# Mode products in two halves of the channels, whole-slice loads of x and a row-ordered last pair of groups in an eight-core spectral convolution

## The chip, the cores and the metric

The kernel runs on the 8 cores of one Trainium2 chip. Each core computes 2 of the 16 images, and the cores exchange nothing. The metric is the device time of one launch in microseconds (us), that of the slowest core. A core has five engines with an instruction stream each: TensorE (PE in the profile; its weight loads are shown apart as PEld), VectorE (DVE), ScalarE (ACT), GpSimd (POOL) and SyncE (SP), which here only issues transfers. Engines wait for each other by semaphores.

## The reference

Two layers work on 16 images of 64 channels with 128 x 128 points. The first is a convolution in the Hartley domain, of which only 20 x 20 modes are kept:

```python
x_ht = dht_2d(x)
out_ht = zeros.at[:, :, :20, :20].set(compl_mul2d(x_ht[:, :, :20, :20], w1))
y = dht_2d(out_ht) / (H * W)
y = gaussian_smoothing_4d(y)
y = y * (abs(fftfreq(W)) <= 0.25)
```

`compl_mul2d` sums products of `x_ht`, of `w1` and of both with mirrored modes over the input channels. The smoothing goes over images, channels, rows and columns, so neighbouring images enter. The second layer, with `_bn` a normalization by stored means and variances, is

```python
out = _conv3x3(_bn(y, bn0), w1)
out = _prelu(_bn(out, bn1), prelu1_a)
out = _bn(_conv3x3(out, w2), bn2) + y
return _prelu(out, prelu2_a)
```

## The kernel before, in words

Everything is written by hand, in one order per engine; no scheduler moves anything. The order of the work is the order of the statements in each engine's function, and what may start when is told by semaphores.

**x, modes, mixing.** The smoothing over images is folded into the table of the first transform, so a core reads 10 images for its 2. x comes as 32 slices (`NX`) of 2 channels of all 10 images: 128 rows by 2560 elements, 1.31 MB. SyncE loads each slice as two halves (`X_PIECES`, L340) into a `ring` of five places (`XR`), after VectorE has done with the slice that lay there. ScalarE rounds each half to `x_hi` (L492), VectorE subtracts that from x to get the rest `x_lo` (L750), and TensorE multiplies the table with both: 20 products with `x_hi` (two parts of the table) and 10 with `x_lo` a slice (L1020, L1026), summed in one bank. ScalarE copies the sum out, TensorE transposes it (two matmuls on an identity, L1000, between the two sorts of products of the next slice), and VectorE's `take_turned` copies it to `tbuf`, which holds for each frequency one column for each image and channel (2 x 64 = 128). After the last slice, 40 mode matmuls (L1040; twice for 20 modes) use 128 columns of `tbuf` as weights and a stretch of `MODES_WIDE` = 92 columns of the table `f2_sb` as data, 41 of which are used; the table follows x in SyncE's queue. They fill two banks, first the outer modes, then the inner ones. ScalarE copies both to `hbuf`, GpSimd and VectorE each form half of the sums of mirrored modes `xx` (L302, L303, `sums_of_mirrored`), and TensorE mixes channels: 200 matmuls with the weights `wmix`, which come through the ring after x (L1057). ScalarE's `diff` (L516) and VectorE's `mixed` (L787) add the mirrored products. In this time GpSimd splits the weights of the convolutions into `w_hi` and `w_lo` (L439), which needs the square roots of the variances: VectorE's `variances` before the mirrored sums, ScalarE's root, VectorE's `refine_root` between them.

**The second layer.** Channel smoothing, the inverse transform and the first convolution follow, then for each image nine groups (`G`) of the second convolution, 18 in all, numbered 0 to 17 here. The convolution is done by columns in a transformed form: a group is four pairs of columns (`e`) over all 128 rows. For each step `j` ahead, GpSimd makes `v_f`, ScalarE rounds it to `v_hi`, VectorE makes the rest `v_lo` (L862, function `lo`, two groups ahead at most), and TensorE runs 24 products in three sorts (L1189) and some products with row functions that add the residual (L1214). ScalarE copies one bank to `m12` (L631), GpSimd forms sums and differences `pq`, VectorE adds (`sum2`, L880), applies the last PReLU (`final_sum`, L890), and ScalarE and VectorE scatter the result to its columns in `obuf` (L603, L916, `columns`). The last group reads columns that wrap round: VectorE copies two stretches kept from the start of image 1 (L980, L981) ahead of its last group:

```python
for g in range(1, G):
    if g == G - 2:
        dve.wait_ge(kept, 1)
        dve.tensor_copy(v_lo[:, VS], v_lo[:, VS + 1])
        dve.tensor_copy(v_hi[:, VS], v_hi[:, VS + 1]).then_inc(wrapped, 1)
    step(1, g, G)
columns(B - 1, G - 1)
```

`last_sums` does the last group's sum and PReLU in two halves by rows. Middle columns, which the mask makes zero of the first layer, are filled early. Stores are of 512 KB, 64 partitions by 16 rows of 128 (L326, `store_rows`); partitions 0 to 63 hold the upper half of the rows (t = 0), the others the lower (t = 1). Image 0 is stored when it is complete, image 1 after the scatter of group 17: t = 0 by SyncE, t = 1 by ScalarE, four each.

## Time and profile before

| what | value |
| --- | --- |
| median of 3 runs | 338.15 us (337.42 to 338.73) |
| time of the profiled execution | 336.84 us |
| its span on core 4, the slowest | 335.2 us (all cores: 332.7 to 335.2) |
| mean granted clock of TensorE | 0.970 (cores: 0.964 to 0.978) |
| busy: TensorE, weight loads | 292.5 us (87%), 279.5 us (83%) |
| busy: VectorE, ScalarE, GpSimd | 243.2 us (73%), 213.4 us (64%), 102.8 us (31%) |
| moved by transfers | 59.70 MB, mean 178 GB/s |

The span is the time from a core's first instruction to its last; the 1.6 us between it and the time of the execution lie around it. Two executions are not alike, so a sum is made against the profiled execution and then carried to the median. All rows below are of core 4. A busy TensorE needn't be at its peak: matmuls overlap, and the end of one is modelled.

### The profile page before, as it was taken

To read this page: it belongs to the slowest core of one execution; us is meant where nothing else is said; L and a number is where in the kernel's file an instruction comes from. 1 tells how busy PE (TensorE), PEld (TensorE's weight loads), DVE (VectorE), ACT (ScalarE), POOL (GpSimd) and SP (SyncE) were. 2 spreads that over 40 slices of the span, in tenths; PEclk is the share of its full clock that TensorE was granted. 3 is DMA by queue.
4 is the path that set the end of the run, shared out by engine and by line. 5 is a ranking of instruction groups with operands and counts; after the bars stand their busy time and mean duration, and the time that the engine had idled before them with its cause. 6 is when DMAs were issued, how large, how long until landed. Compare 5 with 4: busy or idle time off the path is not lost.

```text
span 334.2 us, 6931 instructions; the slowest of 8 cores (332.7 to 335.2 us)
## 1 busy us (share of the span) xinstructions
PE 290.9 (87%) x2328; PEld 279.5 (84%) x2328; DVE 242.3 (72%) x360; ACT 213.6 (64%) x314; POOL 102.8 (31%) x121
## 2 busy tenths in 40 slices
PE   0899999989999989999999999999999999968400
PEld 0789899989999979899999798999999999968400
DVE  0678788878889878656565348998886887999800
ACT  2667676667676767210025568798998999977500
POOL 8000000000000000022685038476555457783300
PEclk9999999999999999999999999999999999979955
DMA  6999999999999999998000000000000005960087
GB/s 175 333 330 342 342 339 335 310 326 331 348 337 339 336 295 334 334 335 282 15 2 2 1 0 2 2 0 4 2 0 2 0 2 127 223 157 0 1 247 255
DMA packets 13545, 59.69 MB, mean 179 GB/s; under 512 B 1740, under 2 KB 2504, under 8 KB 12488
## 3 DMA queue, kind: packets, MB, share of 16 engines
q1 hardware_dynamic: 13192, 57.16, 53.1%
q10 hardware_dynamic: 320, 2.10, 1.9%
q8 instruction: 19, 0.31, 0.4%
q14 instruction: 14, 0.11, 0.1%
HBM read 50.87 MB, written 8.39 MB: 177 GB/s over the span
## 4 chain that ended last, share of the span: by engine, by line
PE 43%; DMA 30%; DVE 8%; ACT 5%; issue 5%; POOL 3%; SPq 1%; DVEq 0%; ACTq 0%; POOLq 0%
DMA ring<-in_x_dram 30%; PE bank L1189 10%; PE bank L1057 7%; PE bank L1139 7%; PE bank L1175 3%; PE bank L1105 3%; PE bank L1020 3%; PE bank L1040 3%; DVE x_lo L750 3%; PE bank L1214 3%; ACT x_hi L492 2%; PE bank L1151 2%; DVE obuf L916 2%; PE bank L1026 1%; DVE mixed L787 1%
## 5 line engine op out<-in xcount | busy, mean ns | idle before, releaser
L750 DVE TENSOR_TENSOR x_lo<-ring,x_hi 128x1280 fp32r<-128x1280 f32 (+1 forms) x65 | 94.8, 1466 | 18.0 <-ACT x_hi L492 17.2
L492 ACT ACTIVATE x_hi<-ring 128x1280 fp32r<-128x1280 f32 (+1 forms) x65 | 81.8, 1259 | 39.6 <-DMA ring<-in_x_dram 39.0
L1020 PE MATMUL bank<-x_hi,fwd_split 128*80 128x256 f32 x640 | 85.6, 284 | 15.7 <-ACT x_hi L492 15.5
L1020 PEld LDWEIGHTS bank<-x_hi,fwd_split 128*80 128x80 f32 x640 | 77.1, 150 | 19.7 <-issue 19.6
L1189 PE MATMUL bank<-v_hi,w_hi 128*128 128x256 f32 x144 | 42.7, 296 | 5.1 <-POOL v_lo L462 3.0
L302 POOL TENSOR_TENSOR xx<-hbuf 64x40 f32<-64x40 f32 (+1 forms) x8 | 2.7, 337 | 140.3 <-ACT hbuf L503 137.4
L1026 PE MATMUL bank<-x_lo,fwd_split 128*80 128x256 f32 x320 | 44.3, 284 | 0.0
L1189 PE MATMUL bank<-v_hi,w_lo 128*128 128x256 f32 x144 | 40.8, 283 | 0.0
L1189 PE MATMUL bank<-v_lo,w_hi 128*128 128x256 f32 x144 | 40.7, 282 | 0.0
L603 ACT ACTIVATE obuf<-y,coef 64x256 f32<-64x256 f32 (+2 forms) x51 | 35.7, 701 | 4.2 <-DVE y L890 2.5
L1026 PEld LDWEIGHTS bank<-x_lo,fwd_split 128*80 128x80 f32 x320 | 37.3, 148 | 0.0
L1189 PEld LDWEIGHTS bank<-v_hi,w_hi 128*128 128x128 f32 x144 | 27.5, 191 | 6.1 <-issue 5.8
L386 POOL TENSOR_TENSOR v_f<-act_f 128x512 f32<-128x512 f32 x18 | 21.0, 1165 | 23.9 <-DVE act_f L847 23.9
L1189 PEld LDWEIGHTS bank<-v_lo,w_hi 128*128 128x128 f32 x144 | 27.7, 192 | 0.3
L396 POOL TENSOR_TENSOR pq<-m 128x256 f32<-128x256 f32 x18 | 16.9, 936 | 35.6 <-ACT m L631 31.4
L1189 PEld LDWEIGHTS bank<-v_hi,w_lo 128*128 128x128 f32 x144 | 27.6, 192 | 0.0
L862 DVE TENSOR_TENSOR v_lo<-v_f,v_hi 128x1024 fp32r<-128x1024 f32 x18 | 25.6, 1421 | 1.8 <-ACT v_hi L620 1.4
L847 DVE SCALAR_TENSOR_TENSOR act_f<-neg,coef,bank 128x512 f32<-128x512 f32 x18 | 13.4, 743 | 14.7 <-ACT neg L597 14.6
L1057 PE MATMUL bank<-xx,ring 128*128 128x112 f32 x200 | 22.5, 275 | 0.0
L1057 PEld LDWEIGHTS bank<-xx,ring 128*128 128x128 f32 x200 | 22.4, 192 | 0.0
L740 DVE COPY tbuf<-bank 128x160 f32<-128x160 f32 x32 | 14.4, 449 | 10.0 <-PE bank L1000 10.0
L620 ACT ACTIVATE v_hi<-v_f 128x1024 fp32r<-128x1024 f32 x18 | 19.1, 1061 | 2.3 <-PE bank L1214 1.6
(133 smaller groups left out, 506.8 us busy)
## 6 DMA issues: line engine op xcount, KB each, us to landing
ring<-in_x_dram SPq DMA_DIRECT2D x63, 640.0 KB, 16.5
ring<-in_wmix_dram SPq DMA_DIRECT2D x10, 640.0 KB, 19.1
out_dram<-obuf SPq DMA_DIRECT2D x12, 512.0 KB, 5.7
out_dram<-obuf ACTq DMA_DIRECT2D x4, 512.0 KB, 11.0
w_f<-in_wconv_dram SPq DMA_DIRECT2D x1, 768.0 KB
f_sb<-in_f2tab_dram SPq DMA_DIRECT2D x1, 487.0 KB, 18.5
ring<-in_x_dram SPq DMA_DIRECT2D x1, 384.0 KB, 17.2
prow_sb<-in_prow_dram SPq DMA_DIRECT2D x1, 320.0 KB, 17.8
```

The lines of the kernel that those rows point to most:

```text
L386: pool.tensor_tensor(v[:, :, 0:4:3, :], a[:, :, 0:N].rearrange("p e (h s) -> p e s h", s=2), a[:, :, 2:2 + N].rearrange("p e (h s) -> p e ...
L396: pool.tensor_tensor(pq[:, :, 0], m12[:, :, 0], m12[:, :, 1], ALU.add)
L492: act.activation(x_hi[:, n % 2, part], ring[:, n % XR, part], ACT.Copy).then_inc(x_hi_ready, 1)
L603: last = act.activation(dst, src, ACT.Copy, scale=sign)
L620: last = act.activation(v_hi[:, at:at + 4], v_f[:, (G * b + j) % AR], ACT.Copy)
L750: dve.tensor_tensor(x_lo[:, n % 2, part], ring[:, n % XR, part], x_hi[:, n % 2, part].bitcast(F32), ALU.subtract).then_inc(x_lo_ready, 1)
L862: last = dve.tensor_tensor(v_lo[:, at:at + 4], v_f[:, n % AR], v_hi[:, at:at + 4].bitcast(F32), ALU.subtract)
L1020: pe.matmul(full, fwd_split[:, t, i * NF:i * NF + BF], x_hi[:, n % 2, i * XW:(i + 1) * XW], start=i + t == 0, stop=False)
L1026: last = pe.matmul(full, fwd_split[:, 0, i * NF:i * NF + BF], x_lo[:, n % 2, i * XW:(i + 1) * XW], start=False, stop=i == BI - 1)
L1057: last = pe.matmul(flat[:, at:at + MIX_WIDE], ring[:, n % XR, m * 128:(m + 1) * 128], xx[cut][:, x_at:x_at + MIX_WIDE], start=True, stop=True)
L1139: last = pe.matmul(bank[:, z_bank(b, n), 0:12 * NP], w[:, 2 * kh + t, :], v[:, 12 * k + t:12 * k + t + 12, :], start=m == 0, stop=m == len ...
L1189: last = pe.matmul(halves[m], w[:, 2 * m + t, :], v[:, at:at + 4, m, :], start=t == 0 and k == 0 and m == ms[0], stop=t == 1 and k == 2 an ...
```

## The change

1. **Modes by channels.** `tbuf` is kept in two parts of 32 channels (`CH`) of both images. A mode matmul has 64 columns of weights and 48 of data, and there are 80 in place of 40. Those of the first part are done two modes at a time between slices 18 and 27 (`MODES_EARLY`), ahead of the products of the slice, and ScalarE copies them out in slices 23 and 29 (`EARLY_OUT`). Those of the second part follow x; ScalarE copies image 0, VectorE image 1. The variances move between VectorE's two mirrored sums, root and refinement behind them.
2. **The table.** A base of 64 KB is loaded ahead of x, and GpSimd makes the table by eight operations of 441 elements and a fill; the transfer of 487 KB after x is gone.
3. **x.** Slices 0 to 27 are loaded whole, by one transfer each; the last four (`HALVED`) come in halves as before. The pieces that ScalarE and VectorE work on stay as they were.
4. **Groups 16 and 17 by rows.** Together they cover eight `e`; now each does all eight for half of the rows of every image half (16 + 16 rows), with as many products of as many columns. Both then need the last `v_lo` and the wrapped copies, which move one step up. `last_sums` goes. When group 16 is scattered, SyncE stores the first half of image 1 (both t, four transfers); after group 17 it stores the rest of t = 0 and ScalarE the rest of t = 1, two each.

```diff
-MODES_WIDE, MIX_WIDE = 92, 112
+MODES_WIDE, MIX_WIDE = 48, 112
+HALVED = 4
+CH = C // 2
+MODES_EARLY = {n: (2 * (n - 18), 2 * (n - 18) + 1) for n in range(18, 28)}
+EARLY_OUT = {23: 0, 29: 1}
...
+                if n < NX - HALVED:
+                    if n >= XR:
+                        sp.wait_ge(x_lo_ready, XS * (n - XR) + XS)
+                    sp.dma_start(ring[:, n % XR, :], src).then_inc(x_in[n % XR], 16)
+                    return
...
+            sp.dma_start(f2_base[:, :, :], f2tab).then_inc(f2_in, 16)
             for n in range(NX):
                 load(n)
...
-            sp.dma_start(f2_sb[:, :], f2tab).then_inc(f2_in, 16)
...
             sp.wait_ge(last_mid_ready, FILL)
+            for written in cols_out:
+                sp.wait_ge(written, G * B - 1)
+            for part in range(FILL // 2):
+                for t in range(2):
+                    store_rows(sp, B - 1, t, slice(part * C // FILL, (part + 1) * C // FILL))
             sp.wait_ge(cols_out[0], G * B)
-            for part in range(FILL):
+            for part in range(FILL // 2, FILL):
                 store_rows(sp, B - 1, 0, slice(part * C // FILL, (part + 1) * C // FILL))
...
+            pool.tensor_tensor(f2_part[:, 0], sa, cw1, ALU.mult)
+            link(pool.tensor_tensor(f2_part[:, 1], ca, sw1, ALU.mult))
...
+                if n in EARLY_OUT:
+                    act.wait_ge(modes_full, EARLY_OUT[n] + 1)
+                    for b in range(B):
+                        for dst, src in modes_pieces(b, 0, EARLY_OUT[n]):
+                            last = act.activation(dst, src, ACT.Copy)
+                    last.then_inc(early_modes_out, 1)
             take_rows(NX - 1)
+            for cut in range(2):
+                act.wait_ge(modes_full, cut + 3)
+                for dst, src in modes_pieces(0, 1, cut):
+                    last = act.activation(dst, src, ACT.Copy)
+                last.then_inc(modes_out[0], 1)
             act.wait_ge(inv_ready, 1)
             act.activation(root[:, :], inv[:, :], ACT.Sqrt).then_inc(root_ready, 1)
...
-                if g == G - 2:
+                if g == G - 3:
                     dve.wait_ge(kept, 1)
...
+            def form_modes(part, ks):
+                for at_k in ks:
+                    cut = int(at_k >= len(OUTER_MODES))
+                    k = at_k - cut * len(OUTER_MODES)
+                    e = (OUTER_MODES, INNER_MODES)[cut][k]
+                    for f in range(2):
+                        at = (f * KE + e) * KE
+                        last = pe.matmul(bank[0:B * CH, MODES_BANK[cut], k * KE:k * KE + MODES_WIDE],
+                                         tbuf[:, f * K + e % K, part].rearrange("w b c -> w (b c)"),
+                                         f2_sb[:, at:at + MODES_WIDE], start=f == 0, stop=f == 1)
+                    if at_k in (len(OUTER_MODES) - 1, K - 1):
+                        last.then_inc(modes_full, 1)
             for n in range(NX):
+                if n in MODES_EARLY:
+                    if n == 18:
+                        pe.wait_ge(f2_made, 1)
+                        pe.wait_ge(rows_out, 16)
+                    form_modes(0, MODES_EARLY[n])
...
+            pe.wait_ge(early_modes_out, 2)
+            form_modes(1, range(K))
...
+                            if by_rows:
+                                i = 16 * (g - G + 2)
+                                src = src.rearrange("p e (t h) -> p e t h", t=2)[:, :, :, i:i + 16]
+                                dst = dst.rearrange("p e (t h) -> p e t h", t=2)
...
+                if by_rows:
+                    pe.wait_ge(v_lo_ready, B * G)
+                    pe.wait_ge(wrapped, 1)
```

On TensorE, between the `x_lo` products of slice 17 and the `x_hi` products of slice 18, before:

```order
L1026 MATMUL bank<-x_lo,fwd_split 80x256 [waits x_lo_ready]
L1026 MATMUL bank<-x_lo,fwd_split 80x256 x4
L1020 MATMUL bank<-x_hi,fwd_split 80x256 [waits rows_ready,x_hi_ready]
L1020 MATMUL bank<-x_hi,fwd_split 80x256 x9
L1000 MATMUL bank<-ident_sb,rows_sb 128x80 [waits rows_ready,rows_out]
```

and in the changed program, where `f_sb` is the table `f2_sb`:

```order
L1097 MATMUL bank<-x_lo,fwd_split 80x256 [waits x_lo_ready]
L1097 MATMUL bank<-x_lo,fwd_split 80x256 x4
L1069 MATMUL bank<-f_sb,tbuf 64x48 [waits f2_made,rows_out]
L1069 MATMUL bank<-f_sb,tbuf 64x48 x3
L1091 MATMUL bank<-x_hi,fwd_split 80x256 [waits rows_ready,x_hi_ready]
L1091 MATMUL bank<-x_hi,fwd_split 80x256 x9
```

Four mode matmuls now stand ahead of the first product of the slice; the other nine slices to 27 have four each as well, without the waits.

On VectorE, around the wrapped copies near the end of image 1 (`y<-pq,bank` is a group's sum, `y<-y,pcol_sb` its PReLU), before:

```order
L890 SCALAR_TENSOR_TENSOR y<-y,pcol_sb 128x512 [waits y2_ready,cols_out_act,cols_out_dve]
L862 TENSOR_TENSOR v_lo<-v_f,v_hi 128x1024 [waits v_hi_ready]
L916 TENSOR_SCALAR obuf<-y,coef 64x4x64 [waits y3_ready]
L916 TENSOR_SCALAR obuf<-y,coef 64x4x64
L880 TENSOR_TENSOR y<-pq,bank 128x4x2x64 [waits pq_ready,conv_full,y3_ready]
L980 COPY v_lo<-v_lo 128x256 [waits kept]
L981 COPY v_hi<-v_hi 128x256
```

and in the changed program:

```order
L962 SCALAR_TENSOR_TENSOR y<-y,pcol_sb 128x512 [waits y2_ready,cols_out_act,cols_out_dve]
L1031 COPY v_lo<-v_lo 128x256 [waits kept]
L1032 COPY v_hi<-v_hi 128x256
L933 TENSOR_TENSOR v_lo<-v_f,v_hi 128x1024 [waits v_hi_ready]
L969 TENSOR_SCALAR obuf<-y,coef 64x4x64 [waits y3_ready]
L969 TENSOR_SCALAR obuf<-y,coef 64x4x64
```

The copies moved ahead of the last rounding part, behind which they stood by a whole step. The matmuls of group 16 now wait for both.

In SyncE's queue, the last stores, before:

```order
L326 DMA out_dram<-obuf 64x2048 [waits last_mid_ready,cols_out_act]
L326 DMA out_dram<-obuf 64x2048 x3
L128 UNCONDITIONAL_BRANCH [waits stored0,stored1]
```

and in the changed program:

```order
L359 DMA out_dram<-obuf 64x2048 [waits last_mid_ready,cols_out_act,cols_out_dve]
L359 DMA out_dram<-obuf 64x2048 x3
L359 DMA out_dram<-obuf 64x2048 [waits cols_out_act]
L359 DMA out_dram<-obuf 64x2048
L135 UNCONDITIONAL_BRANCH [waits stored0,stored1]
```

SyncE issues six stores of image 1 where it issued four, the first four of them behind group 16.

## Rows read from the trace of the kernel before

**Rows 1.** The page's 40 equal slices of the span: GB/s moved.

```profile
GB/s 142 323 334 338 332 341 334 328 318 335 337 333 338 344 312 331 337 321 302 17 2 2 1 0 2 2 0 4 0 2 2 0 2 128 221 156 0 3 250 250
```

**Rows 2.** The chain that ended last, by line, in shares of the span.

```profile
DMA ring<-in_x_dram 30%; PE bank L1189 10%; PE bank L1057 7%; PE bank L1139 7%; PE bank L1175 3%; PE bank L1105 3%; PE bank L1020 3%; PE bank L1040 3%; DVE x_lo L750 3%; PE bank L1214 3%; ACT x_hi L492 2%; PE bank L1151 2%; DVE obuf L916 2%
```

**Rows 3.** Timeline of ScalarE: start, us, engine, line, operation, tiles, count [idle before].

```profile
9.07 1.27 ACT L492 ACTIVATE x_hi<-ring 128x1280 fp32r<-128x1280 f32 x1 [3.37 <-DMA ring<-in_x_dram]
...
80.09 1.28 ACT L492 ACTIVATE x_hi<-ring 128x1280 fp32r<-128x1280 f32 x1 [0.30 <-DMA ring<-in_x_dram]
...
133.79 2.53 ACT L492 ACTIVATE x_hi<-ring 128x1280 fp32r<-128x1280 f32 x3 [1.15 <-DMA ring<-in_x_dram]
```

**Rows 4.** Timeline of TensorE, first products of slices 30 and 31.

```profile
131.88 2.51 PE L1020 MATMUL bank<-x_hi,fwd_split 128*80 128x256 f32 x20
...
135.56 2.51 PE L1020 MATMUL bank<-x_hi,fwd_split 128*80 128x256 f32 x20
```

**Rows 5.** Timeline of all engines, from the modes to the mixing.

```profile
141.20 9.14 PE L1040 MATMUL bank<-f_sb,tbuf 128*128 128x92 f32 x80
...
145.52 0.26 ACT L501 ACTIVATE hbuf<-bank 128x105 f32<-128x105 f32 x1 [0.86 <-PE bank L1040]
...
148.15 0.27 POOL L303 TENSOR_TENSOR xx<-hbuf 64x40 f32<-64x40 f32 x1
...
150.18 10.01 PE L1057 MATMUL bank<-xx,ring 128*128 128x112 f32 x88
```

**Rows 6.** Groups by line and form, weight loads: busy us, mean ns | idle before.

```profile
L1026 PEld LDWEIGHTS bank<-x_lo,fwd_split 128*80 128x80 f32 x320 | 37.2, 148 | 0.0
...
L1040 PEld LDWEIGHTS bank<-f_sb,tbuf 128*128 128x128 f32 x80 | 9.0, 192 | 0.4 <-issue 0.4
...
L1000 PEld LDWEIGHTS bank<-ident_sb,rows_sb 80*128 80x128 f32 x64 | 8.2, 141 | 0.5 <-issue 0.5
```

**Rows 7.** Timeline of the weight loads, the last transposes.

```profile
140.14 0.20 PEld L1000 LDWEIGHTS bank<-ident_sb,rows_sb 80*128 80x128 f32 x2 [0.53 <-issue]
```

**Rows 8.** Timeline of GpSimd and VectorE during and behind the mixing.

```profile
159.97 2.47 DVE L787 TENSOR_TENSOR mixed<-bank,diff 64x4 f32<-64x4 f32 x12 [1.91 <-ACT diff L516]
...
177.60 2.36 POOL L439 TENSOR_TENSOR w_lo<-w_g,w_hi 128x1024 fp32r<-128x1024 f32 x1
...
184.62 0.77 DVE L836 TENSOR_TENSOR u_lo<-u,u_hi 128x588 fp32r<-128x588 f32 x1 [0.79 <-ACT u_hi L557]
```

**Rows 9.** Timeline of VectorE while GpSimd is idle.

```profile
268.87 1.22 DVE L862 TENSOR_TENSOR v_lo<-v_f,v_hi 128x1024 fp32r<-128x1024 f32 x1
```

**Rows 10.** Timeline of TensorE, VectorE and ScalarE in the last two groups.

```profile
304.24 1.19 DVE L890 SCALAR_TENSOR_TENSOR y<-y,pcol_sb 128x512 f32<-128x512 f32 x1 [0.24 <-DVE y L880]
304.84 0.36 PE L1189 MATMUL bank<-v_hi,w_hi 128*128 128x256 f32 x1
305.35 1.75 DVE L862 TENSOR_TENSOR v_lo<-v_f,v_hi 128x1024 fp32r<-128x1024 f32 x1
...
307.25 0.36 PE L1189 MATMUL bank<-v_hi,w_hi 128*128 128x256 f32 x1 [1.47 <-DVE v_lo L862]
...
310.43 0.82 DVE L981 CAST v_hi<-v_hi 128x256 fp32r<-128x256 f32 x1
...
311.39 0.36 PE L1189 MATMUL bank<-v_hi,w_hi 128*128 128x256 f32 x1 [0.43 <-DVE v_hi L981]
...
316.76 1.46 ACT L603 ACTIVATE obuf<-y,coef 64x256 f32<-64x256 f32 x2 [1.28 <-DVE y L909]
```

**Rows 11.** Windows: us, busy (count) of PE, PEld, DVE, ACT, POOL, PEclk, DMA share, GB/s.

```profile
294.00:296.00 2.00, 0.00 (x0) 0.00 (x0) 2.00 (x3) 1.83 (x3) 2.00 (x2) 1.00 0.94 221
298.00:300.00 2.00, 2.00 (x11) 2.00 (x11) 2.00 (x3) 2.00 (x3) 1.52 (x3) 0.50 0.35 98
318.00:319.00 1.00, 0.00 (x0) 0.00 (x0) 0.06 (x1) 0.22 (x1) 0.00 (x0) 0.65 0.00 0
326.00:328.00 2.00, 0.00 (x0) 0.00 (x0) 0.00 (x0) 0.00 (x0) 0.00 (x0) 0.50 1.04 348
```

152 lines of the change are left out of this document (85 added, 67 removed).

## The prediction

> **What bounds the kernel now.** I read the page's 40 slices first, then the chain that ended last, then the timelines of three places. The slices show transfers that never pause for almost half of the span: the core moves about 330 GB/s until 159 us [rows 1]. The chain gives 30% of the span to the arrival of x [rows 2]: up to 134 us the transfers lead. ScalarE takes the first half-slice at 9.07 us and the first piece of slice 31 at 133.79 us: 124.7 us for 31 slices, 4.02 us each [rows 3]. TensorE needs only 3.68 us for a slice (135.56 less 131.88) [rows 4], so it has 0.34 us to spare in each and is a close second. After x the path is TensorE's alone: 40 mode matmuls, in the trace 80 passes with a weight load each (9.14 us), then the mixing [rows 5]. At the end come vector work and, from the last scatter at 318.22 [rows 10], 17.0 us of bare stores.
>
> **Modes in two parts.** The weights of a mode matmul go from 128 columns to 64, its row of data from 92 to 48; the number of matmuls doubles. The old 80 passes take 9.0 us, 112.6 ns each [rows 6]. What a pass with 64 weight columns costs is not in the trace. From below: a weight load of 128 columns lasts 192 ns, one of 80 columns 148 ns [rows 6], 0.92 ns a column; 64 columns fewer save 59 ns, and a pass takes 54. From above: 112.6 ns, if nothing gets cheaper. Nearest is the pair of transposes: two loads in 0.20 us of which one lasts 0.141, so one follows the other by 0.06 us [rows 6, 7]. I take 60 ns, with 54 to 71 as its likely width.
>
> The early half costs eight passes, 0.48 us, in each of slices 18 to 27, where TensorE had 0.34 us to spare: from slice 18 on TensorE is the bound. Whole slices add to that, because the first product of a slice now waits for all of it. Slice 17 is complete where ScalarE takes its second half, at 80.09 us [rows 3]; with 0.2 us for the small table that is now loaded ahead of x, and 1.28 us for ScalarE's copy, TensorE begins slice 17 at 81.57. The rounding parts come a little later than it wants them, so 3.8 us for that slice, then 13 slices of 3.68 and 4.8 us of modes: slice 31 begins at 81.57 + 3.8 + 47.8 + 4.8 = 138.0, where it began at 135.56 [rows 4]. That is **+2.4 us**. The last four slices still come in halves, which buys nothing once TensorE is behind.
>
> Then the second part. Of its 80 passes the first 36 fill the outer modes: 2.2 us where it was 4.05. The evacuation and the mirrored sums follow: before, from the end of the 36 passes (145.25) to ScalarE's first copy 0.27 us, and from there to the end of GpSimd's last sum 2.90 us (145.52 to 148.42) [rows 5]. ScalarE and VectorE now copy one image each, in as many instructions, and GpSimd's sums, the longest piece, are unchanged, so I keep 3.3 us with 0.1 for the start. Mixing begins 5.5 us after the modes instead of 8.98 (150.18 less 141.20): **-3.5 us**. The inner modes (80 passes, 4.8 us) are done by then. So the front gives -1.1 us; with 54 ns a pass -1.8, with 71 ns +0.2.
>
> Three edits of the front cost nothing. The early copies (six on ScalarE in slice 23, two in slice 29, at 0.26 us or so [rows 5]) fit beside the two copies of 1.28 us that fill ScalarE's 4.02 us [rows 3]. The square root, moved behind the modes, is needed when GpSimd splits the weights; GpSimd ends that at 179.96 and VectorE asks for it at 184.62 [rows 8], so this cover is 4.7 us thick, and were it gone GpSimd would be the bound from there. VectorE's signs and coefficients now come after both mirrored sums and delay its first added modes by some 5 us, an estimate from their places; of each 4.5 us of mixing it uses 2.5 [rows 5, 8], so it has caught up by the fourth of five groups. The table that is no longer loaded (0.5 MB) lay behind x; only the mixing weights and the splitting come sooner, by 1.3 us, and neither is late.
>
> **The table made by GpSimd.** Eight operations of 441 elements, by the 2.36 us for 1024 [rows 8] about 1.02 us each, 9 us with their links, beside the first subtractions of x on VectorE. An operation with two SBUF inputs on VectorE took 1.22 us without GpSimd beside it [rows 9] and 1.75 with it [rows 10]; three of them lose 1.6 us, and TensorE's spare 0.34 us a slice has made that good before slice 17: nothing. The Trainium skill (SBUF — State Buffer, section Who interferes with whom) says more: the port pair that VectorE and GpSimd share is an exclusive lock, and whoever comes second is blocked until the other's instruction ends. By that the three would lose up to 3.1 us, some 0.8 of which I estimate would be left at slice 17, and the sum would be -1.9. The 0.5 us of the rows speaks for a part of an instruction, not a whole one.
>
> **The last two groups by rows.** VectorE's two copies of wrapped rows move ahead of its last rounding part. Before, the final sum ended at 305.43, the rounding ran from 305.35 to 307.10, and TensorE, which had begun group 16 at 304.84, went on at 307.25 [rows 10]. Now the copies (0.8 us each [rows 10]) come first, to 307.0, then the rounding, 1.22 to 1.75 us: TensorE begins group 16, and all of it, at 308.4. From its first product to the end of its scatter a group takes 7.5 us: group 17 took 6.83 us from 311.39 to 318.22 [rows 10], after six products at 0.12 us. So group 16 is scattered at **315.9**, and the first half of image 1 can be stored; group 17 follows by its 3.6 us of products, at **319.5**, where it ended at 318.22.
>
> Stores: before, eight of 512 KB from 318.2 to the end of the span at 335.2, with nothing moved until 319 [rows 11]. SyncE alone, storing both halves in turn, moved 221 GB/s; both queues together 348 [rows 11]. Now from 315.9 with 1.2 us to the first byte: 3.6 us alone at 0.22 MB/us is 0.8 MB, to 320.7; then both until ScalarE's two stores are out, 2.1 MB in 6.4 us, to 327.1; then SyncE's last 1.29 MB alone, 5.8 us, to 332.9, and 0.7 us, an estimate, for the last completion: 333.6 for 335.2, **-1.6 us**. If the last piece ran at 348, -3.7; if the first stretch brings nothing, 0.
>
> **Sum.** -1.1 - 1.6 = -2.7 us. The profiled execution took 336.84 us (span 335.2), 1.3 us under the median of the three runs, 338.15. So 334.1 by that execution and **335.4 us** by the median. A measurement of this kernel can tell about 0.5% (1.7 us) from no change.
>
> **Rivals.** *Narrow weights are no cheaper (slower).* The place is the mode matmul. At 112.6 ns a pass the early half costs 0.9 us a slice: slice 31 begins 6.6 us later, the second part takes the 9.0 us that the whole took, and the time is 338.15 + 6.6 - 1.6 = 343.1. It decides from 81 ns: there 80 early and 80 late passes eat up all of the gain. Against it speak the transposes at 60 ns; for it, that the mixing's passes, with other rows of data and the same 128 columns of weights, also take 114 ns (88 in 10.01 us [rows 5]), so that the trace cannot part a cost by columns from a fixed one. *Whole slices come faster.* If x arrives 3.5% sooner (3.88 us a slice), slice 17 is complete 2.4 us earlier and the time is 333.0; TensorE's own 3.68 us and its modes allow no more. The trace speaks against: transfers are busy all the time [rows 1]. The Trainium skill (DMA: Bandwidth & Descriptors, section Bandwidth) asks to batch transfers to 1 MiB or more for three quarters of the peak; halves are 0.66 MB, whole slices 1.31. *The tail gives nothing.* TensorE now waits 3.4 us ahead of group 16. Behind its idle stretch through 294 to 296 the granted clock stood at 0.50 for 298 to 300, with 11 products in 2 us [rows 11] where 17 fit at full clock. The same here costs both scatters about 1.5 us, and the time is 337.0. It is the same where SyncE's alternation of halves is slower than 221 GB/s.
>
> **Chances.** My forecast 0.55, with a range of its own of 333.4 to 337.2; faster arrival 0.18; no gain in the tail 0.20; no cheaper passes 0.07. The range of 332.6 to 338.0 takes in the first three but for their edges. Faster by over 0.5% (under 336.46): 0.46 of the first, all of the second, a little of the third: 0.68. Within 0.5%: 0.23. Slower: 0.09.
>
> **What would show it.** Right: mode passes of about 60 ns; slice 31 begun some 2.4 us later in TensorE's row; mixing at 149.1; x still at 4.0 us a slice; the first store of the last two groups 3.6 us ahead of the last scatter; SyncE's stores the last to land. Wrong: passes over 80 ns, mixing after 150.2, x under 3.9 us a slice, a wait of VectorE on GpSimd's splitting, or a granted clock of 0.50 in group 16.

## The result, and the profile after the change

The changed kernel is slower: 339.75 us, median of 11 runs, against 337.47 us for the kernel before in the same sessions; ratio 1.0067, 95% interval 1.0045 to 1.0090. One of the 11 executions, of 360.84 us, is of a slower state that the kernel before shows at times too (361.18 us), and the ratio leaves it out. The forecast was 335.4 us, 0.8% under the median then known, with a range of 332.6 to 338.0; the chance given to "slower by over 0.5%" was 0.09. The profiled execution took 339.42 us, its slowest core (6) 337.8, where 334.1 and a core that ends earlier than before were forecast: 5.3 us apart.

The chain that ended last, by line, in the page of the changed kernel:

```profile
span 337.8 us, 7084 instructions; the slowest of 8 cores (333.5 to 337.8 us)
...
PE bank L1091 14%; DMA ring<-in_x_dram 13%; PE bank L1262 11%; PE bank L1203 7%; PE bank L1097 7%; PE bank L1239 3%; DVE x_lo L815 3%; PE bank L1298 3%; DVE mixed L858 3%; PE bank L1169 3%; PE bank L1069 2%; PE bank L1215 2%; PE bank L1145 1%; ACT x_hi L554 1%; DVE v_lo L933 1%
```

The arrival of x had 30% of the chain [rows 2]; now it has 13%, and the products of x themselves (L1091, L1097) have 21%. TensorE's timeline from slice 17 on says where that begins (core 6; start and length in us):

```profile
80.67 2.52 PE L1091 MATMUL bank<-x_hi,fwd_split 128*80 128x256 f32 x20
...
84.44 0.67 PE L1069 MATMUL bank<-f_sb,tbuf 128*64 128x48 f32 x8
85.03 2.59 PE L1091 MATMUL bank<-x_hi,fwd_split 128*80 128x256 f32 x20
87.46 0.30 PE L1051 MATMUL bank<-ident_sb,rows_sb 80*128 80x80 f32 x2
87.56 1.38 PE L1097 MATMUL bank<-x_lo,fwd_split 128*80 128x256 f32 x10
88.86 0.67 PE L1069 MATMUL bank<-f_sb,tbuf 128*64 128x48 f32 x8
89.46 2.59 PE L1091 MATMUL bank<-x_hi,fwd_split 128*80 128x256 f32 x20
...
128.62 2.52 PE L1091 MATMUL bank<-x_hi,fwd_split 128*80 128x256 f32 x20
...
132.29 2.52 PE L1091 MATMUL bank<-x_hi,fwd_split 128*80 128x256 f32 x20
...
139.66 2.52 PE L1091 MATMUL bank<-x_hi,fwd_split 128*80 128x256 f32 x20
...
145.41 4.84 PE L1069 MATMUL bank<-f_sb,tbuf 128*64 128x48 f32 x80
150.82 14.40 PE L1121 MATMUL bank<-xx,ring 128*128 128x112 f32 x127 [0.57 <-POOL xx L322]
```

A slice without modes takes 3.67 us (132.29 less 128.62), as before [rows 4]; one with eight mode passes 4.43 us (89.46 less 85.03). From slice 18 to slice 27 each takes 4.43 us on all eight cores. The eight passes so cost 0.76 us and not 0.48, and slice 31 begins at 139.66 on core 6. The 80 late passes cost what was forecast, 4.84 us, 60.5 ns each, and mixing begins 5.41 us after them. The weight loads show where part of the 0.28 us a slice lies:

```profile
88.86 0.54 PEld L1069 LDWEIGHTS bank<-f_sb,tbuf 128*64 128x64 f32 x8 [0.17 <-issue]
```

Ahead of the first of the eight TensorE loads nothing for 0.17 us, and waits for nothing that the profile names.

VectorE and GpSimd during the mixing (core 6):

```profile
159.92 1.82 POOL L487 TENSOR_TENSOR w_f<-w_f,prow_sb 128x768 f32<-128x768 f32 x1
162.19 0.82 POOL L500 CAST w_hi<-w_f 128x768 fp32r<-128x768 f32 x1 [0.46 <-POOL w_f L487]
163.16 1.81 POOL L501 TENSOR_TENSOR w_lo<-w_f,w_hi 128x768 fp32r<-128x768 f32 x1
```

```profile
160.16 1.59 DVE L792 TENSOR_TENSOR coef<-pcol_sb,coef 128x3 f32<-128x3 f32 x1
...
162.26 0.78 DVE L798 TENSOR_SCALAR u<-u,coef 128x2 f32<-128x2 f32 x1 [0.18 <-DVE coef L794]
...
163.21 1.78 DVE L799 TENSOR_SCALAR yr<-yr,coef 128x2 f32<-128x2 f32 x1
...
165.05 13.48 DVE L858 TENSOR_TENSOR mixed<-bank,diff 64x4 f32<-64x4 f32 x66
```

Three operations on two or three elements take 1.6, 0.8 and 1.8 us; others of their size between them, where GpSimd pauses, take 0.15 to 0.22. Each of the three ends with an operation of GpSimd that had begun before it: at 161.75, 163.04 and 164.99, and GpSimd's at 161.74, 163.01 and 164.97. VectorE begins its 66 added modes 14.2 us after the mixing (5.6 before), does them without a pause, and ends 27.7 us after the start of the mixing (26.8 before: 173.37 and 3.59 us more in the kernel before). On seven of the eight cores the last added mode ends 5.4 us after the last product of the mixing begins, where all cores of the kernel before have 4.5. On core 2 it is 4.5 as well: there VectorE's small operations meet only one of GpSimd's two operations of 1.8 us (one takes 1.51), and the added modes begin 12.6 us after the mixing, not 14.2. So it is in e0 and e6 (below) too: cores that meet both long operations have 5.4 us, cores that meet one or none 4.5.

The tail, TensorE's first product of group 16, ScalarE's scatters of groups 16 and 17, and windows of the core:

```profile
309.70 0.36 PE L1262 MATMUL bank<-v_hi,w_hi 128*128 128x256 f32 x1 [2.77 <-DVE v_lo L933]
```

```profile
317.47 1.54 ACT L669 ACTIVATE obuf<-y,coef 64x256 f32<-64x256 f32 x2
321.13 1.46 ACT L669 ACTIVATE obuf<-y,coef 64x256 f32<-64x256 f32 x2 [2.13 <-DVE y L962]
```

```profile
310.00:312.00 2.00, 2.00 (x12) 2.00 (x11) 1.73 (x3) 0.00 (x0) 0.00 (x0) 0.55 0.00 0
312.00:314.00 2.00, 2.00 (x13) 2.00 (x12) 0.90 (x3) 1.60 (x3) 0.83 (x2) 0.60 0.00 0
314.00:316.00 2.00, 2.00 (x17) 2.00 (x17) 0.62 (x1) 1.37 (x2) 0.60 (x1) 1.00 0.00 0
...
322.00:324.00 2.00, 0.00 (x0) 0.00 (x0) 0.04 (x1) 0.59 (x1) 0.00 (x0) 0.96 1.07 262
...
326.00:328.00 2.00, 0.00 (x0) 0.00 (x0) 0.00 (x0) 0.00 (x0) 0.00 (x0) 0.50 1.06 348
328.00:330.00 2.00, 0.00 (x0) 0.00 (x0) 0.00 (x0) 0.00 (x0) 0.00 (x0) 0.50 0.95 201
330.00:332.00 2.00, 0.00 (x0) 0.00 (x0) 0.00 (x0) 0.00 (x0) 0.00 (x0) 0.50 1.00 238
332.00:334.00 2.00, 0.00 (x0) 0.00 (x0) 0.00 (x0) 0.00 (x0) 0.00 (x0) 0.50 1.03 336
```

After a wait of 2.77 us the granted clock drops to means of 0.55 and 0.60 in two windows of group 16 (0.50 is the lower of its two levels); from its first product to the end of its scatter (319.01) the group takes 9.3 us. Group 17 is out 3.6 us later, as forecast. The stores run at 348 GB/s for two microseconds and then at 201 and 238, while both queues are at work.

### The profile page after: what moved, and what is told of

Read it like the earlier page. It is cut to its first block, busy times and chain, and to the rows that moved or that the text cites. A ratio compares the mean times of both kernels' runs of the same rounds, so it can differ in the third digit from the quotient of the medians.

```text
span 337.8 us, 7084 instructions; the slowest of 8 cores (333.5 to 337.8 us)
## 1 busy us (share of the span) xinstructions
PE 294.3 (87%) x2409; PEld 283.1 (84%) x2409; DVE 246.8 (73%) x362; ACT 212.6 (63%) x322; POOL 112.7 (33%) x130
## 4 chain that ended last, share of the span: by engine, by line
PE 54%; DVE 13%; DMA 13%; issue 6%; ACT 4%; POOL 3%; SPq 1%; DVEq 0%; POOLq 0%; ACTq 0%
PE bank L1091 14%; DMA ring<-in_x_dram 13%; PE bank L1262 11%; PE bank L1203 7%; PE bank L1097 7%; PE bank L1239 3%; DVE x_lo L815 3%; PE bank L1298 3%; DVE mixed L858 3%; PE bank L1169 3%; PE bank L1069 2%; PE bank L1215 2%; PE bank L1145 1%; ACT x_hi L554 1%; DVE v_lo L933 1%
## 5 line engine op out<-in xcount | busy, mean ns | idle before, releaser
L815 DVE TENSOR_TENSOR x_lo<-ring,x_hi 128x1280 fp32r<-128x1280 f32 (+1 forms) x65 | 95.0, 1504 | 12.7 <-ACT x_hi L554 12.6
L1091 PE MATMUL bank<-x_hi,fwd_split 128*80 128x256 f32 x640 | 83.3, 285 | 15.0 <-ACT x_hi L554 15.0
L554 ACT ACTIVATE x_hi<-ring 128x1280 fp32r<-128x1280 f32 (+1 forms) x65 | 78.0, 1248 | 27.6 <-DMA ring<-in_x_dram 27.5
L1091 PEld LDWEIGHTS bank<-x_hi,fwd_split 128*80 128x80 f32 x640 | 77.2, 151 | 16.8 <-issue 16.2
L1262 PE MATMUL bank<-v_hi,w_hi 128*128 128x256 f32 x144 | 43.4, 301 | 5.9 <-DVE v_lo L933 3.0
L1097 PE MATMUL bank<-x_lo,fwd_split 128*80 128x256 f32 x320 | 44.4, 284 | 0.2 <-DVE x_lo L815 0.2
L1262 PE MATMUL bank<-v_lo,w_hi 128*128 128x256 f32 x144 | 41.4, 288 | 0.0
L1097 PEld LDWEIGHTS bank<-x_lo,fwd_split 128*80 128x80 f32 x320 | 37.1, 148 | 0.4 <-issue 0.4
L1262 PEld LDWEIGHTS bank<-v_hi,w_hi 128*128 128x128 f32 x144 | 28.3, 196 | 6.8 <-issue 6.4
L1262 PEld LDWEIGHTS bank<-v_lo,w_hi 128*128 128x128 f32 x144 | 28.4, 197 | 0.3
L442 POOL TENSOR_TENSOR pq<-m 128x256 f32<-128x256 f32 x18 | 15.7, 873 | 38.7 <-ACT m L697 34.5
L543 ACT ACTIVATE rows_sb<-bank 80x256 f32<-80x256 f32 x32 | 11.9, 373 | 21.4 <-PE bank L1097 21.2
```

What stands on the lines that cost most here:

```text
L442: pool.tensor_tensor(pair_part(pq, ne, 0), m1, m2, ALU.add)
L554: act.activation(x_hi[:, n % 2, part], ring[:, n % XR, part], ACT.Copy).then_inc(x_hi_ready, 1)
L815: dve.tensor_tensor(x_lo[:, n % 2, part], ring[:, n % XR, part], x_hi[:, n % 2, part].bitcast(F32), ALU.subtract).then_inc(x_lo_ready, 1)
L1091: pe.matmul(full, fwd_split[:, t, i * NF:i * NF + BF], x_hi[:, n % 2, i * XW:(i + 1) * XW], start=i + t == 0, stop=False)
L1097: last = pe.matmul(full, fwd_split[:, 0, i * NF:i * NF + BF], x_lo[:, n % 2, i * XW:(i + 1) * XW], start=False, stop=i == BI - 1)
L1262: last = pe.matmul(dst, w[:, 2 * m + t, :], src, start=t == 0 and k == 0 and m == ms[0], stop=t == 1 and k == 2 and m == 2)
```

## The experiments

Their stages, each the median of the eight cores of one profiled execution, in us from the start of the span (before: one execution; ratios are to the kernel before, with their 95% intervals):

| kernel | late modes begin | mixing begins | last added mode ends | PReLU of group 15 ends | VectorE's last scatter ends | span | ratio |
| --- | --- | --- | --- | --- | --- | --- | --- |
| before | 140.98 | 149.96 | 176.73 | 309.61 | 317.55 | 333.88 | 1 |
| changed | 144.13 | 149.55 | 176.94 | 310.42 | 319.79 | 335.59 | 1.0067 (1.0045 to 1.0090) |
| e0 changed, again | 144.64 | 150.05 | 177.78 | 311.17 | 320.42 | 336.11 | 1.0074 (1.0055 to 1.0093) |
| e1 modes by the transposes | 144.30 | 149.73 | 177.32 | 310.66 | 320.27 | 336.02 | 1.0073 (1.0045 to 1.0100) |
| e2 variances first | 144.38 | 151.04 | 178.29 | 311.69 | 320.98 | 336.72 | 1.0117 (1.0091 to 1.0144) |
| e3 rounding part first | 144.72 | 150.13 | 177.83 | 311.87 | 319.38 | 335.78 | 1.0021 (1.0001 to 1.0042) |
| e4 old tail | 144.71 | 150.13 | 177.42 | 310.52 | 318.82 | 335.66 | 1.0035 (1.0013 to 1.0057) |
| e5 new tail alone | 140.36 | 149.33 | 176.09 | 309.25 | 319.13 | 334.82 | 1.0013 (0.9990 to 1.0036) |
| e6 two stretches | 142.04 | 147.45 | 174.27 | 307.73 | 317.75 | 333.32 | 0.9964 (0.9947 to 0.9982) |
| e7 halves | 144.74 | 150.15 | 176.97 | 310.43 | 320.14 | 335.81 | 1.0034 (1.0013 to 1.0055) |
| e8 norms early | 148.46 | 153.90 | 180.70 | 314.08 | 324.34 | 339.97 | 1.0166 (1.0140 to 1.0192) |
| e9 order and stores | 144.64 | 150.06 | 177.69 | 311.12 | 318.84 | 334.88 | 1.0016 (0.9989 to 1.0044) |
| e10 stores by halves | 144.41 | 149.82 | 177.49 | 310.96 | 321.14 | 334.27 | 1.0009 (0.9992 to 1.0026) |
| e11 best | 141.98 | 147.40 | 174.22 | 307.53 | 316.30 | 330.06 | 0.9853 (0.9830 to 0.9875) |
| e12 best, halves | 142.24 | 147.65 | 174.46 | 307.75 | 315.90 | 329.60 | 0.9855 (0.9830 to 0.9879) |
| e13 old front, best tail | 141.17 | 150.15 | 176.92 | 309.86 | 318.87 | 331.77 | 0.9903 (0.9873 to 0.9934) |
| e14 narrow data | 140.69 | 154.08 | 182.75 | 315.53 | 323.54 | 340.09 | 1.0166 (1.0139 to 1.0194) |
| e15 best, rounding part first | 142.29 | 147.70 | 174.58 | 308.70 | 316.22 | 330.16 | 0.9866 (0.9850 to 0.9882) |

The changed kernel was run once more beside e10, e11 and e12 (e0, no edit):

> The changed kernel once more, beside the three others on one chip. All theories: ratio to before 1.005 to 1.009, stages as in its first profile (medians of the cores: slice 31 some 2 us later than before, last scatter some 2 us later, from there to the end of the span 15.8 us).

It came out as in its first comparison. Stages of two executions of the same kernel (changed and e0) differ by up to 0.8 us; differences under that are read from single rows or from the ratio.

**The early modes: e1, e6, e14, e13.** e1 moves the stretch of modes within the slice:

```diff
-                if n in MODES_EARLY:
...
-                    form_modes(0, MODES_EARLY[n])
...
                 if n > 0:
                     turn_rows(n - 1)
+                if n in MODES_EARLY:
...
+                    form_modes(0, MODES_EARLY[n])
```

> Edit: in slices 18 to 27 of the changed kernel the mode matmuls stand behind the transposes, not ahead of the slice's first product. Theory A (each change of TensorE from products of x to mode matmuls and back costs some 0.14 us, which the transposes pay already): the eight passes add about 0.5 us to a slice in place of 0.75, slice 31 begins 2.0 to 2.7 us sooner, the mixing too, and the time is about 2 us under the changed kernel's (ratio to the kernel before about 1.001). Rival (x as whole slices arrives later than TensorE wants it, so that the modes are not the bound): slices 18 to 27 still take 4.3 us or more, with a wait for x in them, and the time falls by under 0.7 us.

TensorE in e1 (core 7):

```profile
96.61 0.67 PE L1069 MATMUL bank<-f_sb,tbuf 128*64 128x48 f32 x8
...
101.04 0.67 PE L1069 MATMUL bank<-f_sb,tbuf 128*64 128x48 f32 x8
```

A slice takes 4.43 us as before the edit, with no wait for x in it, and the time is the same. The theory that the transposes already pay for the change of kind falls; the stretch has its price in both places. e6 makes two stretches of the ten:

```diff
-MODES_EARLY = {n: (2 * (n - 18), 2 * (n - 18) + 1) for n in range(18, 28)}
+MODES_EARLY = {18: range(0, 10), 23: range(10, 20)}
```

> Edit: the twenty early modes of the changed kernel are done ten at a time, ahead of slices 18 and 23, not two at a time ahead of ten slices. Theory A, mended (each stretch of mode passes costs 0.28 us at its two ends, wherever it stands, and 58 ns a pass between): two stretches of 40 passes cost 2 x (0.28 + 2.32) = 5.2 us in place of 7.5, slice 31 and the mixing come 2.3 us sooner and the time falls by about 2 us (ratio to before about 1.001). Rival (TensorE's ten short stretches are not what holds slice 31 back; x is): the slices behind the stretches wait for x, slice 31 begins less than 1 us sooner.

e6, TensorE (core 1), and VectorE's added modes:

```profile
83.91 2.53 PE L1069 MATMUL bank<-f_sb,tbuf 128*64 128x48 f32 x40
86.37 2.58 PE L1091 MATMUL bank<-x_hi,fwd_split 128*80 128x256 f32 x20
...
142.64 4.84 PE L1069 MATMUL bank<-f_sb,tbuf 128*64 128x48 f32 x80
148.05 4.13 PE L1121 MATMUL bank<-xx,ring 128*128 128x112 f32 x35 [0.58 <-POOL xx L322]
```

```profile
158.46 7.37 DVE L858 TENSOR_TENSOR mixed<-bank,diff 64x4 f32<-64x4 f32 x36
167.17 2.48 DVE L858 TENSOR_TENSOR mixed<-bank,diff 64x4 f32<-64x4 f32 x12 [1.34 <-ACT diff L582]
171.28 3.58 DVE L858 TENSOR_TENSOR mixed<-bank,diff 64x4 f32<-64x4 f32 x18 [1.63 <-ACT diff L582]
```

Forty passes take 2.46 us to the next product. On all eight cores slice 22, with the second stretch at its end, takes 6.23 us and the slice behind it 3.74, 2.61 over two bare ones of 3.68: forty passes of 58 ns, and 0.29 us. The late modes and the mixing come 2.1 us sooner than in the changed kernel, and the kernel is now faster than before. The last added mode comes 2.7 us sooner: on core 1 VectorE's coefficients end at 158.4, before GpSimd's first long operation at 159.62 (1.81 us), so nothing holds them up there, and VectorE waits again for ScalarE within the mixing. e14 asks what a pass costs, with 48 columns of data and the old 128 of weights in the kernel before:

```diff
-MODES_WIDE, MIX_WIDE = 92, 112
+MODES_WIDE, MIX_WIDE = 48, 112
```

> Edit: in the kernel before the mode matmuls take 48 columns of the table in place of 92, with 128 columns of weights as before. If a pass is priced by its weights: 110 ns or more, no gain. If by the columns of data: 55 to 70 ns, and mixing some 3.5 us sooner without any split by channels. If by both added: some 85 ns, mixing some 1.6 to 2.2 us sooner (41 of 220 columns go).

Windows of TensorE (busy, granted clock, DMA share, GB/s) in e14, core 0:

```profile
141.00:144.00 3.00, 3.00 (x28) 1.00 1.00 343
145.00:147.00 2.00, 2.00 (x11) 0.50 1.01 358
149.00:154.00 5.00, 5.00 (x25) 0.50 0.99 322
```

At full clock a pass takes 112 ns, what it took with 92 columns [rows 6]: its price is that of the weights. Then the granted clock falls to 0.50 and passes take 213 ns; so it is on all eight cores, after 32 to 52 of the 80 passes. With 64 columns of weights and as little data the clock stayed at full, and the late passes follow each other by 58 ns. The Trainium skill (TensorE: Matmul & The Clock Gate, section LDWEIGHTS) prices a weight load by its columns divided by 1.2, in ns: 107 for 128 and 53 for 64; the trace agrees, with 112 and 58 from one pass to the next. e13 leaves the front as it was and takes the best tail (the fourth part of the change with the first half of e9's diff and that of e10):

> Edit: the kernel before with the mended tail alone (rounding part behind the sum of group 14, stores by halves of the partitions). If the modes in two stretches carry their part of the best kernel's gain (theory A): ratio 0.990 to 0.995, half of the 0.985 of the best kernel. If the tail carries all of it: 0.985 to 0.988.

0.9903 against the 0.9853 of e11: the tail carries about two thirds of the best kernel's gain, the changed front with its modes in two stretches a third.

**VectorE behind the modes: e2, e8.** e2 puts variances and root back to their old place:

```diff
...
             take_turned(NX - 1)
+            variances()
...
                 if cut == 0:
-                    variances()
-            refine_root()
+                    refine_root()
```

> Edit: variances and square root of the changed kernel stand again where they stood before the change (ahead of the second part of the modes, the refinement between the two mirrored sums). Theory B (VectorE comes late to its added modes because the variances now lie behind the first mirrored sums and because its small coefficient operations wait for whole operations of GpSimd): no operation of one to three elements takes over 0.5 us, the first added mode is some 6 us behind the start of the mixing in place of 14, the last some 4.3 us behind the mixing's last product in place of 5.2 to 5.4, and all that follows is 0.9 us sooner (ratio to before about 1.004). Rival (VectorE had caught up, as the prediction has it): the added modes end at the same distance from the mixing, and the time is the same.

The distance from the last mixing product to the last added mode falls from 5.4 us on seven cores of the changed kernel to 4.5 on all eight, about as expected. But the variances' 3 us no longer lie beside 9 us of modes: the first mirrored sums of VectorE, which now copies an image itself, come later, the mixing begins 6.7 us after the late modes in place of 5.4, and the time rises. e8 moves the whole chain beside x:

```diff
+                if n == NORMS_AFTER:
+                    for dst, src in ((pcol_sb[:, :], pcol), (prow_sb[:, :, :], prow)):
+                        sp.dma_start(dst, src).then_inc(norm_in, 16)
...
+                if n >= ROOT_AT - 1 and n - ROOT_AT + 1 < 5:
+                    (variances, lambda: None, refine_root, signs, coefficients)[n - ROOT_AT + 1]()
...
```

> Edit: in the changed kernel the normalization tables are loaded behind slice 18, and variances, root, refinement, signs and coefficients are done by VectorE and ScalarE in slices 24 to 28, none of them behind x. Theory B (VectorE's chain behind the modes delays the added modes beyond what the mixing covers): the first added mode is 6 us behind the start of the mixing in place of 14, the last 4.3 to 4.6 us behind the last mixing product in place of 5.2, and the time falls by 0.6 to 1.2 us (ratio to before about 1.004). Rival (it was covered): same distances at the end of the mixing, no gain. The mirrored sums themselves don't move, so the mixing starts when it did.

The distance falls to 4.5 us on all cores here too, but the late modes begin 4.3 us later. TensorE (core 2) in slice 25:

```profile
118.56 0.30 PE L1051 MATMUL bank<-ident_sb,rows_sb 80*128 80x80 f32 x2
119.57 0.79 PE L1097 MATMUL bank<-x_lo,fwd_split 128*80 128x256 f32 x5 [0.71 <-DVE x_lo L818]
120.97 0.79 PE L1097 MATMUL bank<-x_lo,fwd_split 128*80 128x256 f32 x5 [0.60 <-DVE x_lo L818]
121.69 0.67 PE L1069 MATMUL bank<-f_sb,tbuf 128*64 128x48 f32 x8
```

With two buffers for each of `x_hi` and `x_lo`, 3 us more on VectorE in this slice make TensorE wait at once (6.1 us for it in place of 4.4 on all eight cores), idle share or not. Both runs show the mechanism and no gain; that its price in the changed kernel is 0.9 us on seven of eight cores follows from the distances alone.

**x: e7, e12.** All slices in halves:

```diff
-x_in = [sem(f"x_in{s}") for s in range(XR)]
+x_in = [[sem(f"x_in{s}_{h}") for h in range(XS)] for s in range(XR)]
...
-                    sp.dma_start(ring[:, n % XR, :], src).then_inc(x_in[n % XR], 16)
...
```

> Edit: all slices of x in the changed kernel come in halves again. Theory (whole slices bring the first product 2.3 us later and make TensorE begin the slice at which it becomes the bound some 1.2 us later, and the transfers run no faster whole): first product at 10.5, slice 31 and the time about 1.2 us sooner (ratio to before about 1.003). Rival (whole slices arrive faster, which pays for their later start): slice 17 complete at 79.7 or later in place of 79.1 (medians of eight cores), no gain in the time or a loss.

The first product is at 10.66 (median) where whole slices give 12.73, slice 17 is complete at 79.72 where whole ones give 79.07 and the kernel before 79.74, and the late modes begin no sooner. The ratio is 0.3% lower than the changed kernel's, which the two intervals and the stages don't support as a gain. On the best kernel (e12, the diff of e7 on e11):

> Edit: the run before, with x in halves throughout. If whole slices cost (first product 2.3 us later, TensorE bound from a later start): up to 1 us under the run before. If they pay (0.65 us earlier arrival of slice 17, as the first comparison showed): up to 0.7 us over it. Within 0.5 us: it doesn't matter how x is cut.

0.9855 and 0.9853: how x is cut doesn't matter. That whole slices come faster isn't shown: slice 17 is complete at 79.07 in one execution of the changed kernel and at 79.62 in the other (e0), and at 79.21 and 79.19 in e11 and e12. TensorE is the bound by then.

**The tail: e4, e5, e3, e9, e10, e11, e15.** e4 takes the tail out of the change, in all the places of its fourth part, e5 is the tail alone in the kernel before; of e4:

```diff
-                if g == G - 3:
+                if g == G - 2:
...
-            for part in range(FILL // 2):
-                for t in range(2):
-                    store_rows(sp, B - 1, t, slice(part * C // FILL, (part + 1) * C // FILL))
```

> Edit: the last two groups, the wrapped copies and the stores of the changed kernel as they were before the change; the front stays changed. Theory C (rows and early stores lose as they stand): the time is 0.5 to 1 us under the changed kernel's (ratio to before about 1.004). The prediction as it stands (the tail gains 1.6 us, and the front loses all the more): the time is 1.6 us over the changed kernel's (ratio about 1.011).

> Edit: the kernel before with the changed tail alone (groups 16 and 17 by rows, copies one step up, early stores by SyncE). Theory C (the tail as it stands loses by itself): some 0.8 to 1.2 us slower than the kernel before, ratio 1.002 to 1.005. The prediction as it stands: 1.6 us faster, ratio 0.995. Rival (the tail loses only behind the changed front): 1.000 or less.

e4 is 0.3% under the changed kernel; e5 can't be told from the kernel before, and the forecast of 0.995 lies outside its interval. So the front loses about 0.35% and the tail 0.1 to 0.4%. e3 changes VectorE's order:

```diff
+                if (b, g) == (B - 1, G - 4):
+                    dve.wait_ge(conv_full, B * G - 3)
+                    lo(b, G - 1)
+                    dve.wait_ge(kept, 1)
+                    dve.tensor_copy(v_lo[:, VS], v_lo[:, VS + 1])
+                    dve.tensor_copy(v_hi[:, VS], v_hi[:, VS + 1]).then_inc(wrapped, 1)
                 if g >= 0:
                     sum2(b, g)
```

> Edit: VectorE's last rounding part and the two wrapped copies of the changed kernel move ahead of the sum of group 14. Theory C (in the tail VectorE's order makes TensorE wait 2.8 us ahead of group 16, and the granted clock of 0.5 behind that wait stretches the group): TensorE goes from group 15 to group 16 with under 1 us of waiting, the granted clock of group 16 is 0.9 or more, the last scatter comes 3 to 4 us sooner, and the time is about 3 us under the changed kernel's (ratio to before about 0.998). Rival (VectorE's sums then come late instead, and it is the bound of the tail whatever its order): the last scatter comes less than 1 us sooner. Second rival (the clock falls there with or without the wait): the wait goes, group 16 still takes over 4 us, and the gain is 1 to 2 us.

TensorE's first product of group 16 in e3 (core 0):

```profile
307.14 0.36 PE L1263 MATMUL bank<-v_hi,w_hi 128*128 128x256 f32 x1 [0.74 <-DVE v_hi L993]
```

TensorE is idle for 0.1 to 1.0 us ahead of group 16 on the eight cores, where the changed kernel has 2.8 to 3.0 on six, 1.7 and 1.1 on the others. From its first product to the first of group 17 the group takes 4.0 us on all; in the changed kernel 3.7 on three cores, 5.1 to 5.2 on four and 6.3 on one. Against the PReLU of group 13 the last scatter comes 1.1 us sooner (18.3 in place of 19.5 us), not 3 to 4: the rest goes into the sum of group 14, which now comes 2 us later and holds up GpSimd's sums behind it. e9 does the rounding part behind that sum, and gives ScalarE three of the last four stores:

```diff
                 if g >= 0:
                     sum2(b, g)
+                if (b, g) == (B - 1, G - 4):
+                    lo(b, G - 1)
...
+            for part, t in ((FILL // 2, 1), (FILL - 1, 1), (FILL - 1, 0)):
+                store_rows(act, B - 1, t, slice(part * C // FILL, (part + 1) * C // FILL))
```

> Edit: in the changed kernel VectorE does the last rounding part and the wrapped copies right behind the sum of group 14 (not behind its PReLU), and of the last four stores SyncE makes one and ScalarE three. Theory C (the tail is a chain of VectorE and GpSimd, which the earlier sum shortens; and at the end one queue alone moves only some 220 GB/s, so that a better split saves time): last scatter 2 to 3 us sooner than in the changed kernel, from it to the end of the span about 14.3 us in place of 15.8, time 3.5 us lower (ratio to before about 0.997). Rival (the stores are bound by the memory, not by the number of queues): from the last scatter to the end as before, gain 2 to 3 us.

The scatter gains 1.6 us (17.9 us behind the PReLU of group 13); from there to the end it is 16.0 us as against 15.8, so the number of queues at the end was not it. e10 changes which queue stores what:

```diff
             for part in range(FILL // 2):
-                for t in range(2):
-                    store_rows(sp, B - 1, t, slice(part * C // FILL, (part + 1) * C // FILL))
+                store_rows(sp, B - 1, 0, slice(part * C // FILL, (part + 1) * C // FILL))
...
+            for part in range(FILL // 2):
+                store_rows(act, B - 1, 1, slice(part * C // FILL, (part + 1) * C // FILL))
             columns(G * B - 1)
```

> Edit: of the stores that the changed kernel makes behind group 16, SyncE issues those of the lower partitions and ScalarE those of the upper ones, early and late ones alike; nothing else. Theory D (two queues move 340 GB/s while each stays in its own half of the partitions, and some 200 to 220 while SyncE alternates, alone or beside ScalarE): from the first store on 4.2 MB at 340 GB/s, 12.3 us, so the span ends 13.5 to 14.5 us behind the scatter of group 16 in place of 18.8, if ScalarE's two issues (about 1 us each) delay the last scatter by under 1 us; time 3.5 to 4.5 us under the changed kernel's (ratio to before about 0.995). Rival (the rate falls in the middle because both queues together are bound by the memory): 200 to 250 GB/s in the same place, gain under 1.5 us.

Windows of e10, core 6:

```profile
322.00:324.00 2.00, 0.00 (x0) 0.00 (x0) 0.79 (x2) 1.34 (x2) 0.00 (x0) 1.00 0.94 213
324.00:326.00 2.00, 0.00 (x0) 0.00 (x0) 0.00 (x0) 0.00 (x0) 0.00 (x0) 0.70 1.04 279
326.00:328.00 2.00, 0.00 (x0) 0.00 (x0) 0.00 (x0) 0.00 (x0) 0.00 (x0) 0.50 0.98 336
328.00:330.00 2.00, 0.00 (x0) 0.00 (x0) 0.00 (x0) 0.00 (x0) 0.00 (x0) 0.50 0.99 328
330.00:332.00 2.00, 0.00 (x0) 0.00 (x0) 0.00 (x0) 0.00 (x0) 0.00 (x0) 0.50 1.01 369
332.00:334.00 2.00, 0.00 (x0) 0.00 (x0) 0.00 (x0) 0.00 (x0) 0.00 (x0) 0.50 0.86 311
```

The dip to 201 is gone: from 326 to 334, with two queues at work as in the changed kernel, 311 to 369 GB/s. The gain is 0.65%, half of what was expected, as ScalarE's first bytes come 2.6 us after SyncE's, and SyncE alone still moves 213. From the last scatter to the end of the span it is 13.1 us in place of 15.8. All three together, the diffs of e6 and e10 and the first half of that of e9:

> Edit: the changed kernel with the early modes in two stretches (as in the run of that name), VectorE's last rounding part behind the sum of group 14, and the stores by halves. If A, C and D are right and add up: 3 us from the modes, 0.5 to 1.5 us from VectorE's order, 3.5 to 4.5 us from the stores, 7 to 9 us under the changed kernel's time, ratio to before 0.980 to 0.986. If the gains overlap (an earlier front only meets the same bound of the tail), above 0.990.

e11 is faster than both kernels: 332.55 us against 337.40 before and 339.82 changed, in one session; ratio 0.9853, at the upper edge of what was expected. In it TensorE is idle for 1.7 to 2.0 us ahead of group 16 on seven cores (0.7 on the other), and on five of them the group takes 5.2 us. e15 uses that as a test, with the diff of e3 in place of that of e9; the 2.8 us in its expectation are counted from the start of the last product of group 15's convolution, with the products of the residual in them:

> Edit: the best kernel so far (early modes in two stretches, stores by halves of the partitions), but with the rounding part and the wrapped copies ahead of the sum of group 14 as in the third run. Theory (a wait of 2.8 us ahead of group 16 brings the granted clock down behind it on most cores, one of 1 to 2 us does not): the wait is under 2.1 us on all cores, group 16 takes 4.0 us on all of them where it takes 3.75 to 5.2 in the best kernel, and the time is the best kernel's or up to 0.8 us less (ratio to before 0.983 to 0.986). Rival (the clock falls by itself at that place): group 16 still takes 5.2 us on most cores.

Ahead of group 16, and a window of it, in e11 (core 4):

```profile
305.08 0.36 PE L1265 MATMUL bank<-v_hi,w_hi 128*128 128x256 f32 x1 [1.75 <-DVE v_hi L997]
...
307.00:309.00 2.00, 2.00 (x11) 2.00 (x11) 1.65 (x3) 1.98 (x4) 1.15 (x2) 0.50 0.00 0
```

and a window in e15 (core 7):

```profile
307.00:309.00 2.00, 2.00 (x19) 2.00 (x18) 1.50 (x4) 1.66 (x3) 0.82 (x1) 1.00 0.02 4
```

In e15 the idle time is 0 to 1.0 us, and group 16 takes 3.9 to 4.0 us at a granted clock of 1.00 on all eight cores. The traces of all 15 kernels with these groups by rows, core by core: with 0 to 1.2 us of idle time ahead of group 16 none of 30 cores has the long group (over 4.9 us), with 1.7 to 2.0 us 16 of 31, with 2.7 to 3.1 us 49 of 59. The low clock goes with a wait and not with the place; but the ten cores of the last class without it are those that waited longest (2.96 us and more), so the length of the wait alone doesn't decide. The time is the same, 0.9866: what the clock gives back, the later sum takes.

## Why the prediction was wrong

By its own steps, core 6 after against the numbers forecast, with 5.3 us to explain (339.4 less 334.1):

- **"The early half costs eight passes, 0.48 us, in each of slices 18 to 27."** This failed, and is the largest piece. The pass was right (58 ns from one weight load to the next, early and late, where 60 was taken), but the two ends of a stretch cost 0.28 us more, ten times: 0.76 us a slice, not 0.48. Slice 17 began 0.9 us sooner than forecast, slice 31 at 139.66 in place of 138.0: 1.7 us. The forecast took the price of a pass from long stretches and none of a short one's ends; e1 showed that moving it behind the transposes changes nothing, e6 that the number of stretches does.
- **The second part, -3.5 us.** Right: 11.2 us from slice 31 to the mixing, 11.1 forecast.
- **"So it has caught up by the fourth of five groups."** Failed: 0.9 us. The delay of VectorE was 8.7 us, not 5, since GpSimd's operations held up three of its small ones, to 1.6, 0.8 and 1.8 us, and the mixing's cover ended just short. On core 2, which meets only one of GpSimd's long operations, VectorE caught up, and in e6, where six cores meet none and two meet one, on all. The forecast had weighed this only for the subtractions beside the table, and taken the lesser reading. The Trainium skill (SBUF — State Buffer, section Who interferes with whom) lets the second of VectorE and GpSimd wait for the whole instruction of the first when VectorE reads two inputs from SBUF, or runs in a mode that takes both ports; in this trace the three ends agree within 0.03 us. The 1.6 us operation has two such inputs; in which mode the other two ran, no row shows. Beside the table the two pairs of subtractions took 4.02 and 4.38 us in place of 2.9, so 2.6 us were lost where the forecast had 1.6; no loss is seen at slice 17.
- **Groups 16 and 17.** They begin 2.4 us after the PReLU of group 14 where 3.0 was forecast (the second wrapped copy took 0.28 us, not 0.8), but with the clock of 0.55 to 0.60 group 16 takes 9.3 us from its first product to its scatter in place of 7.5: 1.3 us in sum. That was the rival "the tail gives nothing", at 0.20, and its sign was in the list of what would show the forecast wrong. e3 and e15, which shorten the wait, have a granted clock of 1.00 in group 16 on all cores. That the slowest core of the profiled execution had the low clock is in part luck: three of the eight hadn't.
- **The stores.** From the scatter of group 16 to the end 17.7 us were forecast, and 18.8 passed: 1.1 us. The forecast gave both queues 348 GB/s (its 2.1 MB make 6.0 us at that rate, not its 6.4); with SyncE alternating they moved 348 in one window and then 201 and 238, and e10, where each stays in its own half of the partitions, has no such dip. What in the alternation makes it isn't shown. The early bytes bought 1.7 us (15.3 us from the last scatter to the end against 17.0 before), not 2.9.
- **The rest** is 0.3 us between the last added mode and the PReLU of group 14. This stretch takes 127.9 to 128.5 us on the cores of the kernel before and 128.1 to 128.8 on those of the changed one, so the 0.3 us lie within their spread and stay open.

1.7 + 0.1 + 0.9 + 0.3 + 1.3 + 1.1 = 5.4, as the rows round. No single rival gave "slower" its chance: the only one there was a dearer pass, and that price was right. The losses are four terms of one sign, in steps that the forecast had taken as covered, or had priced at their best row. The largest step that failed is the price of the early modes: 0.76 us a slice where 0.48 was taken, ten times over.
